# Running expert 0 of a top-2 mixture densely over all tokens, and the other seven through sorted slots

**Profiler page.** One profiled execution on the slowest core, in us unless ns is written; L12 is line 12 of the kernel. 1 busy time (PEld: TensorE's weight loads), 2 busy tenths in 40 slices (PEclk: granted clock), 3 DMA queues, 4 the chain that ended last, 5 costly groups with the idle time before them and its releaser, 6 DMA issues.

```text
span 150.2 us, 2708 instructions
## 1 busy us (share of the span) xinstructions
PE 109.2 (73%) x751; PEld 88.7 (59%) x751; DVE 83.0 (55%) x347; ACT 55.6 (37%) x145; POOL 87.9 (59%) x123
## 2 busy tenths in 40 slices
PE   6897799999999997634993999999799696000000
PEld 2277698989999896523341789679669485000000
DVE  0489798686877868455501277557455560601551
ACT  3060577785966747035000522542451431000000
POOL 4580634386776777757750047777777777777000
PEclk9999999999999999965599999999999999755555
DMA  1699991314334151435317833652562611119466
GB/s 38 207 235 361 355 269 33 107 57 149 113 84 148 38 161 40 141 108 160 97 54 188 293 118 77 210 177 64 190 172 71 197 37 37 48 50 299 106 251 240
DMA packets 16658, 21.69 MB, mean 144 GB/s; under 512 B 2560, under 2 KB 11290, under 8 KB 16518
## 3 DMA queue, kind: packets, MB, share of 16 engines
q1 hardware_dynamic: 13478, 15.71, 34.7%
q0 software_dynamic: 2304, 4.27, 8.7%
q10 hardware_dynamic: 864, 1.57, 3.0%
HBM read 10.32 MB, written 11.75 MB: 147 GB/s over the span
## 4 chain that ended last, share of the span: by engine, by line
issue 31%; POOL 27%; DMA 12%; PE 11%; DVE 10%; POOLq 3%; ACT 1%; SPq 1%; DVEq 1%
POOL slots L463 12%; POOL chosen L532 9%; DMA chosen<-result,dst 4%; PE outp L1108 3%; PE gu L1097 3%; DMA picked<-chosen 3%; DMA xs<-slots 2%; POOL rstd L450 2%; DMA x_all<-in_L_attn_x_dram 2%; DMA slots<-rows,slot_i 2%; POOL rstd L410 1%; DVE prod L770 1%; POOLq L67 1%; PE outp L977 1%; PE turned L1089 1%
## 5 line engine op out<-in xcount | busy, mean ns | idle before, releaser
L532 POOL DMA_INDIRECT chosen<-result,dst x40 | 39.0, 975 | 22.6 <-DVE result L910 12.6
L463 POOL DMA_INDIRECT slots<-rows,slot_i x32 | 31.6, 988 | 15.1 <-issue 11.6
L641 ACT ACTIVATE hidden<-gu,b1T 128x256 f32<-128x256 f32 (+1 forms) x32 | 16.5, 528 | 37.3 <-PE gu L1097 36.2
L1108 PE MATMUL outp<-we_sb,hidden 128*128 128x128 f32 x160 | 19.5, 276 | 0.0
L1108 PEld LDWEIGHTS outp<-we_sb,hidden 128*128 128x128 f32 x160 | 18.8, 192 | 0.6
L1097 PE MATMUL gu<-xsT,we_sb 128*128 128x256 f32 (+1 forms) x64 | 18.6, 434 | 0.0
L889 DVE COPY xsT<-turned 128x256 f32<-128x256 f32 (+1 forms) x16 | 7.2, 486 | 18.9 <-PE turned L1089 18.9
L967 PE MATMUL gu<-xnT_high,w_high 128*128 128x256 f32 x56 | 17.4, 310 | 0.0
L977 PE MATMUL outp<-w_sb,prod 128*128 128x128 f32 x128 | 16.1, 279 | 0.0
L968 PE MATMUL gu<-xnT_rest,w_high 128*128 128x256 f32 x56 | 15.8, 282 | 0.0
L969 PE MATMUL gu<-xnT_high,w_rest 128*128 128x256 f32 x56 | 15.8, 282 | 0.0
(11 more groups left out here) (132 smaller groups left out, 178.2 us busy)
## 6 DMA issues: line engine op xcount, KB each, us to landing
slots<-blank SPq DMA_DIRECT2D x1, 2640.0 KB, 9.6
xs<-slots SPq DMA_DIRECT2D x7, 330.0 KB, 3.1
rows_kept<-rows SPq DMA_DIRECT2D x8, 264.0 KB, 2.2
we_sb<-in_L_ffn_w_dram SPq DMA_DIRECT2D x16, 128.0 KB
x_rows<-x_all SPq DMA_DIRECT2D x16, 64.0 KB
x_own<-x_rows SPq DMA_DIRECT2D x1, 1024.0 KB, 7.0
w_sb<-in_L_attn_w_dram SPq DMA_DIRECT2D x3, 256.0 KB, 3.6
x_all<-in_L_attn_x_dram SPq DMA_DIRECT2D x4, 160.0 KB, 3.8
```

Source lines behind the costliest of these rows:

```text
L463: pool.indirect_dma_start(slots, bass.IndirectOffsetOnAxis(ap=slot_i[:, c, n:n + 1], axis=0), rows[:, c % NR, m, k, :], None, bounds_check ...
L532: pool.indirect_dma_start(chosen, bass.IndirectOffsetOnAxis(ap=dst[:, q, j:j + 1], axis=0), result[:, q, j, :], None, bounds_check=T * TOP ...
L641: act.activation(hidden[:, f, lo:hi], hid_ps[:, 2 * n + f, 0:hi - lo], ACT.Gelu, bias=b1T[:, bass.ds(NEF * e + f, 1)]).then_inc(hid_ready, 1)
L1108: mm = pe.matmul(eo_ps[:, n, j - lo, :], hidden[:, f, j * P:(j + 1) * P], we2_sb[:, q, f, :], start=(f == 0), stop=(f == NEF - 1))
```

**Old kernel.**

| | us |
|---|---|
| time, median of 3 (lowest to highest) | 152.34 (150.89 to 154.36) |
| the profiled execution, its own time | 152.14 |
| span of its profile | 150.2 |
| TensorE busy | 109.2 (73%) |
| GpSimd busy | 87.9 (59%) |
| VectorE busy | 83.0 (55%) |
| ScalarE busy | 55.6 (37%) |
| loading and turning slots starts (first transpose of expert 0) | 81.03 |
| first and last scatter of results start | 88.29 and 138.18 |

**Computes.**

```python
# attention block: chunks of 64 positions of all 4 sequences, one after the other
out = fast_weight(x_chunk, a0, a1, a2)     # (silu(x a0) * (x a2)) a1
chunk_loss = mean((out - x_chunk) ** 2)
a0, a1, a2 = (a * (1 - 0.001 * chunk_loss) for a in (a0, a1, a2))
...
x = x + attention(layernorm(x))
# mixture: E = 8, K = 2, D = 128, F = 256, cap = 640
probs = softmax(xf @ router_w + router_b);  topk_p, topk_i = top_k(probs, 2)
topk_p = topk_p / topk_p.sum(-1)
keep = rank_in_expert < cap
h = gelu(buf @ w1[e] + b1[e]);  eo = h @ w2[e] + b2[e]
out[token] += eo * where(keep, topk_p, 0)
x = x + mixture(layernorm(x))
```

**Patch.** Expert 0 leaves the loop. After attention, its two products run over all eight chunks of tokens in the order of attention (`dense_up`, `dense_gelu`, `dense_down`, `dense_bias`); the result, times a gate for each token (zero where expert 0 was not picked or its capacity is exceeded), is added to `x1_all` in SBUF by `dense_add`. The loop runs over seven experts, so 35 result scatters stand where 40 stood. The 32 scatters to slots stay. `chosen` is set to zero by one DMA at the start, since rows that belong to expert 0 are no longer written. The residual rows, stored during attention before, are stored by four DMAs between the slot loads of the second and the third sparse expert, and read back there. The 30 matmuls that kept TensorE busy ahead of the loop go, and the choice of chunk 6's experts stands ahead of the last chunk's normalisation.

```diff
...
+    SPARSE = E - 1
...
                 step(1, 1, 0)
-                with eng.Fori(0, n // 2 - 1) as i:
+                with eng.Fori(0, (n - 3) // 2) as i:
                     step(2 * i + 2, 0, i + 1)
                     step(2 * i + 3, 1, i + 1)
-            return run
-        def by_expert_ahead(step):
-            def run(eng, n):
-                step(0, 0, 0)
-                step(1, 1, 0)
-                with eng.Fori(0, n // 2 - 2) as i:
-                    step(2 * i + 2, 0, i + 1)
-                    step(2 * i + 3, 1, i + 1)
-                step(n - 2, 0, n // 2 - 1)
-                step(n - 1, 1, n // 2 - 1)
+                step(n - 1, 0, n // 2)
             return run
...
         def last_expert(e):
-            return isinstance(e, int) and e == E - 1
+            return isinstance(e, int) and e == SPARSE - 1
...
             if n < 2:
-                eng.wait_ge(result_sent[0], 16 * NJ * (E // 2))
-                eng.wait_ge(result_sent[1], 16 * NJ * (E // 2 - 1))
+                for q in range(2):
+                    eng.wait_ge(result_sent[q], 16 * NJ * (SPARSE // 2))
             lo, hi = PIECES[n]
...
             if n < 2:
-                eng.wait_ge(result_sent[1], 16 * NJ * (E // 2))
+                eng.wait_ge(result_sent[0], 16 * NJ * (SPARSE // 2 + 1))
             lo, hi = PIECES[n]
...
             def load_expert(e, q):
-                sp.dma_start(we1_sb[:, q], we1[bass.ds(e, 1)].rearrange("o d f -> (o d) f")).then_inc(we_loaded[q], 16)
-                sp.dma_start(we2_sb[:, q], we2[bass.ds(e, 1)].rearrange("o (f p) d -> p (o f) d", p=P))\
+                sp.dma_start(we1_sb[:, q], we1[bass.ds(e + 1, 1)].rearrange("o d f -> (o d) f")).then_inc(we_loaded[q], 16)
+                sp.dma_start(we2_sb[:, q], we2[bass.ds(e + 1, 1)].rearrange("o (f p) d -> p (o f) d", p=P))\
                     .then_inc(we_loaded[q], 16)
+            sp.dma_start(dense_w1[:, :], we1[0]).then_inc(dense_w, 16)
+            sp.dma_start(dense_w2[:, :, :], we2[0].rearrange("(f p) d -> p f d", p=P)).then_inc(dense_w, 16)
             load_expert(0, 0)
...
+            sp.wait_ge(zeros_made, 1)
+            sp.dma_start(chosen.rearrange("(r p i) d -> p r (i d)", p=P, i=8),
+                         zeros[:, :].rearrange("p (o d) -> p o d", o=1).to_broadcast([P, TOP * T // (8 * P), 8 * P]))\
+                .then_inc(chosen_zero, 16)
...
                     .then_inc(rows_stored[c % NR], 16)
-                sp.wait_ge(x1_ready, c + 1)
-                for h in range(2):
-                    sp.dma_start(x1_rows[h::2, c * CHUNK:(c + 1) * CHUNK, :].rearrange("m s d -> s m d"),
-                                 x1_all[h * CHUNK:(h + 1) * CHUNK, c, :, :]).then_inc(x1_stored, 16)
...
             def load_slots(e, q, pairs):
-                if not isinstance(e, int):
+                if pairs_before(e):
                     sp.wait_ge(xsT_in_psum, 2 * e - 2)
                     sp.wait_ge(xs_read, 2 * e - 2)
-                rows_of = slots[bass.ds(e * T, CAP), :].rearrange("(p j) r -> p j r", j=NJ)
+                rows_of = slots[bass.ds((e + 1) * T, CAP), :].rearrange("(p j) r -> p j r", j=NJ)
                 begin = 0
...
                 sp.dma_start(xs[:, q, begin:NJ], rows_of[:, begin:NJ, :]).then_inc(xs_loaded[q], 16)
-                if not isinstance(e, int):
+                if pairs_before(e):
                     sp.wait_ge(eo_in_psum, 2 * e - 2)
                     load_expert(e, q)
-                elif e == 1:
-                    sp.wait_ge(x1_stored, 32 * NC)
+                elif not first(e):
+                    sp.wait_ge(dense_added, NC * NM)
+                    sp.wait_ge(eo_in_psum, 1)
+                    for b in range(B):
+                        part = slice((b % 2) * CHUNK, (b % 2 + 1) * CHUNK)
+                        sp.dma_start(token_rows(x1_rows, b), x1_all[part, :, b // 2, :]).then_inc(x1_stored, 16)
+                    sp.wait_ge(x1_stored, 16 * B)
                     sp.dma_start(x1_own[:, :, :], x1_rows.rearrange("b s d -> (b s) d").rearrange("(p i) d -> p i d", i=NT))\
...
-            by_expert(load_slots)(sp, E)
+            by_expert(load_slots)(sp, SPARSE)
...
             rstd_of(2)
+            pool.memset(zeros[:, :], 0.0).then_inc(zeros_made, 1)
...
                     pool.wait_ge(rows_sent[r], 16 * NM * TOP * (NC // NR))
-                for n in range(T * TOP // CAP + 1):
-                    lo, hi = n * CAP, min((n + 1) * CAP, T * TOP)
-                    k = (hi - lo) // P
-                    pool.dma_start(chosen[lo:hi, :].rearrange("(p j) d -> p j d", j=k), blank[:, 0:k, 0:P])\
-                        .then_inc(cleared, 16)
-                pool.wait_ge(cleared, 16 * (T * TOP // CAP + 1))
                 for r in range(NR):
...
+            pool.wait_ge(chosen_zero, 16)
...
-            by_expert(send)(pool, E)
+            by_expert(send)(pool, SPARSE)
...
                 act.wait_ge(zT_in_psum, c + 1)
-                act.copy(zT[:, :], zT_ps).then_inc(zT_ready, 1)
+                act.copy(zT_all[:, c, :], zT_ps).then_inc(zT_ready, 1)
...
                 act.wait_ge(gap_ready, c + 1)
-                act.activation(half_tanh[:, :], gap[:, :], ACT.Tanh, scale=0.5).then_inc(tanh_ready, 1)
+                act.activation(half_tanh[:, c, :], gap[:, :], ACT.Tanh, scale=0.5).then_inc(tanh_ready, 1)
                 act.wait_ge(tanh_ready, c + 1)
                 for k, sign in enumerate((0.5, -0.5)):
-                    act.activation(rows[:, c % NR, :, k, GATE], half_tanh[:, :], ACT.Copy, scale=sign, bias=0.5)\
+                    act.activation(rows[:, c % NR, :, k, GATE], half_tanh[:, c, :], ACT.Copy, scale=sign, bias=0.5)\
                         .then_inc(meta_ready, 1)
...
                     norm_x(c + 3)
+                if c == NC - 1:
+                    act.preload_act_table(ACT.Gelu)
                 turn_z(c - 1)
...
                 chunk(c)
-            weigh(NC - 2)
-            turn_z(NC - 1)
-            address(NC - 1)
-            weigh(NC - 1)
-            act.preload_act_table(ACT.Gelu)
+            def dense_gelu(c):
+                act.wait_ge(dense_hid_in_psum, NEF * (c + 1))
+                for f in range(NEF):
+                    act.activation(dense_hidden[:, c, f, :], dense_hid_ps[:, c % 2, f, :], ACT.Gelu,
+                                   bias=b1T[:, f:f + 1]).then_inc(dense_hid_ready, 1)
...
             act.wait_ge(b1_ready, 1)
+            weigh(NC - 2)
+            dense_gelu(0)
+            dense_gelu(1)
+            turn_z(NC - 1)
+            address(NC - 1)
+            dense_gelu(2)
+            weigh(NC - 1)
+            for c in range(3, NC):
+                dense_gelu(c)
...
                         act.activation(hidden[:, f, lo:hi], hid_ps[:, 2 * n + f, 0:hi - lo], ACT.Gelu,
-                                       bias=b1T[:, bass.ds(NEF * e + f, 1)]).then_inc(hid_ready, 1)
-            by_expert(experts)(act, E)
+                                       bias=b1T[:, bass.ds(NEF * (e + 1) + f, 1)]).then_inc(hid_ready, 1)
+            by_expert(experts)(act, SPARSE)
...
                         .then_inc(s_sq_ready, 1)
-                if last:
-                    normalise_last()
-                if c > 0:
+                if c > 0 and not last:
                     choose(c - 1)
...
                 chunk(c)
+            choose(NC - 2)
+            gap_of(NC - 2)
+            index_of(NC - 2)
             pick_of(NC - 2)
...
+            normalise_last()
             place(NC - 2)
...
+            def dense_bias(c):
+                dve.wait_ge(dense_out_in_psum, c + 1)
+                dve.tensor_tensor(dense_biased[:, c], dense_out_ps[c % 2], b2_sb[:, 0:1].to_broadcast([P, NM, P]), ALU.add)\
+                    .then_inc(dense_biased_ready, 1)
+            dve.wait_ge(b_exp, 32)
+            dense_bias(0)
+            dense_bias(1)
...
+            dve.wait_ge(tanh_ready, NC)
+            first_is, second_is = pick_all[:, :, :, 0, 0], pick_all[:, :, :, 1, 0]
+            dve.tensor_tensor(either[:, :, :], first_is, second_is, ALU.add).then_inc(dense_gate_step, 1)
+            dve.tensor_tensor(differ[:, :, :], first_is, second_is, ALU.subtract).then_inc(dense_gate_step, 1)
+            dve.wait_ge(dense_gate_step, 2)
+            dve.scalar_tensor_tensor(out=tilted[:, :, :], in0=differ[:, :, :], scalar=0.5, in1=half_tanh[:, :, :],
+                                     op0=ALU.mult, op1=ALU.mult).then_inc(dense_gate_step, 1)
+            dve.wait_ge(dense_gate_step, 3)
+            dve.scalar_tensor_tensor(out=ungated[:, :, :], in0=either[:, :, :], scalar=0.5, in1=tilted[:, :, :],
+                                     op0=ALU.mult, op1=ALU.add).then_inc(dense_gate_step, 1)
+            dve.wait_ge(dense_gate_step, 4)
+            dve.scalar_tensor_tensor(out=dense_gate[:, :, :], in0=rank_ps[:, :, :, 0], scalar=CAP - 0.5,
```

(86 more changed lines are left out.)

**Predicted.** GpSimd's scatters were taken to bound the kernel: 6.4 us saved, but the dense expert and the sync queue's stores and reload put the last scatter at 141.3, 3.1 us later than 138.18. Forecast 155.5 us, range 150.0 to 159.0.

**Outcome.** Slower: a run takes 3.4% more time than it did.

The changed kernel takes 156.56 us (median of four, 156.45 to 158.07) against 152.12 us for the kernel before measured beside it: a ratio of 1.0338, with a 95% interval of 1.0254 to 1.0423. It is slower by over 2%. The profiled execution of the changed kernel took 158.07 us, 1.5 us above the median, so differences between the two profiles come out a little larger than those between medians.

The account below looks back on a forecast made before the run.

Parts of the forecast that it names:

- GpSimd sets the pace; five scatters fewer save 6.4 us: GpSimd from first expert to last scatter: forty nearly gapless scatters at 1.28 us, five taken away, 6.4 us saved.
- The dense expert delays the first scatter by 3.5 us: VectorE ahead of the loop: about 9 us of added work in a 7.85 us gap, partly hidden; first results 3.5 us later.
- The rank matmuls: Start of VectorE's last chain ahead of the loop: claimed some 3 us later, behind dense matmuls and GELUs.
- The stores begin near 90 us and take about 6: Sync queue, after the first expert's output: four 256 KB residual stores from about 90 us, taking about 6 us.
- the reload, 7.0 before, and the third sparse expert's slots follow, landing near 100: Sync queue behind the stores: 1 MB reload, 7.0 us before the change, then the third expert's tokens, landing near 100 us.
- The sum: Sync queue path: stores from about 90 us taking about 6, slots landing near 100, second expert's first scatter near 104.
- The second expert's first scatter comes near 104, the last of all at 141.3: GpSimd in the loop: scatter near 104 instead of 98, then 29 steps of 1.28 us; last scatter 3.1 us later.
- The other side: Stores and reload overlap the token load, or dense work hides fully: only 3 us delay against 6.4 saved, 149 us.

**Why the prediction was right: the saving was eaten on the sync queue.**

**The main cause.** The kernel became 3.4% slower because the 1 MB of residual rows is now stored and read back on the sync queue between the slot loads of the second and the third sparse expert (one of the seven left in the loop), behind a wait for the first expert's output. TensorE turns the third expert's slots ahead of the second expert's output product, in program order, so the second expert's results wait for these slots, and GpSimd, which sets the pace of the loop, stands idle for 10.18 us. Moving only the stores and the reload behind the last slot loads took the changed kernel from 156.56 to 144.79 us, 0.9565 of the kernel before. Giving the kernel before only these stores, with the same waits and reload, cost it 9.9 us in the one execution measured and made the same pause of 10.18 us. The prediction named this path, and it is right for that reason; the sizes along it were off both ways.

**GpSimd sets the pace; five scatters fewer save 6.4 us.** Right. With the stores and the reload behind the last slot loads GpSimd runs from 88.70 to 132.13 us with no gap over 0.31, at 1.28 us a scatter. Its last scatter comes 6.05 us earlier than in the kernel before although its first comes 0.41 later, and the time is 6.3 us less (144.79 against 151.09).

**The dense expert delays the first scatter by 3.5 us, through VectorE, whose first copy of tokens moves from 81.58 to about 86.** Wrong in size and in mechanism. The first scatter was 1.84 us late, and the first copy came at 82.75. The rank matmuls came 1.3 us later, not 3 (72.81 against 71.53 for the operation that reads them), and VectorE had finished the dense adds at about 82.8, so that the copy of the second half of the first expert's tokens was not late at all. Nearly all of the 1.84 us is TensorE's: its first eight products in the loop took 4.08 us instead of 2.37, at a granted clock of 0.58 of full. With six warming matmuls put ahead of the loop they took 2.39 us and the first scatter was back at 88.39 us.

**The stores begin near 90 us and take about 6; the reload, 7.0 before, and the third sparse expert's slots follow, landing near 100.** Right in mechanism, with terms that were off. The sum leaves 4 us behind the stores for the reload and the slots together, though a reload of 7.0 us behind 96 would by itself end at 103. In the trace the stores began at 88.36, 1.6 us earlier than forecast, since the first expert was less late. From there to the last landing at 95.50 it was 7.1 us. The reload took 5.0, the slots were asked for only 0.8 us behind its issue, and they landed at 101.47, 6.0 us behind the stores. When the stores stayed in place and only the wait for their landing and the reload were moved behind the last slot loads, the pause of GpSimd was 6.39 us instead of 10.18 in the one profile taken, so these two make 3.8 us of it. How the rest divides between the stores and the wait for the first output ahead of them, no run shows.

On that wait, the Trainium skill's page DMA: Bandwidth & Descriptors, section "Two DMAs through the same engine are not ordered", says that a DMA which reads what an earlier one wrote has to be issued after the earlier one's semaphore has arrived, and that sharing a queue does not replace this. The kernel keeps to this, and the trace shows the reload issued at 95.51, right behind the landing at 95.50; no run here leaves the wait out. What the trace adds is that everything SyncE has to issue later waits too, here the slots. The same page of the Trainium skill, section "Queues, rings and completion order", says that on each DMA engine descriptors are consumed in the order of the ring. The trace fits this: the slots landed in 5.2 us behind the reload and in 5.3 behind the stores, against a median of 3.1 for the slot loads of the changed kernel. No run here separates the order of the ring from the sharing of the DMA engines.

**The second expert's first scatter comes near 104, the last of all at 141.3.** Right in direction, low by 2.4 us and 2.8 us: they came at 106.40 and 144.11. The 2.4 us are made up of stores that began 1.6 earlier than forecast, took 1.1 longer, slots that landed 2.0 later behind them than forecast, and a way from the turn of the slots (101.52) to the scatter that took 4.9 us where the sum leaves 4. In the kernel before the same way, from the turn at 90.29 until the result was weighted at 92.91, took 2.62 us, and a waiting GpSimd starts 0.88 us after that (87.41 to 88.29 for its first scatter). The excess is mostly TensorE's: it had stood idle for 9.20 us, and the twenty output products took 4.47 us instead of 2.40, at a granted clock of 0.50 between 101.5 and 106.4 us. This was not in the sum. That the first expert was forecast too late hid a part of what was missing behind it, which is luck. The remaining 0.4 us are 0.6 of longer steps of GpSimd behind the pause, less 0.2 since 104 and 29 steps of 1.28 make 141.1. The last scatter came 5.93 us later than before where 3.1 were forecast, and the two profiled executions differ by as much (158.07 and 152.14 us). So the forecast of 155.5 us lies nearer to the median of 156.56 than its path lies to the traced one.

**The other side: 149 us if the stores and the reload overlap the slot load, or if the dense work hides fully.** The first did not happen: even with the wait for landing and the reload out of the way, GpSimd's pause was 6.1 us over the usual gap. The second would not have been enough: with six warming matmuls ahead of the loop the first scatter came at 88.39 us, as in the kernel before, and the time was 155.10 us, because the pause stayed.

**What to carry to other kernels.**

A transfer that no one needs soon can still be the most expensive instruction of a loop when its issuing engine waits for it ahead of a load that everyone needs; ask of each wait on a DMA queue what is issued behind it. Look then for whether an in-order engine ties the current result to that load: here the next expert's turn stood ahead of the current expert's output, and turned a late prefetch into a stop of the pace-setting engine. Moving the stores and the reload behind the last of the slot loads was worth 11.8 us, more than the 6.4 us of scatters that the change saved.

**What the hardware showed unexpectedly.**

TensorE's clock fell behind short gaps. In the changed kernel TensorE worked until 80.80 us and then had gaps of 0.72, 0.27 and 0.56 us before the first expert's up products at 83.31, which ran mostly at 1.2 GHz (0.58 of full). In the kernel before it had longer gaps, of 1.25 and 1.30 us, in the same place, behind 30 long warming matmuls in bfloat16, and kept 2.4 GHz. With six such matmuls (1.46 us) put between the dense products and the loop the changed kernel kept it too: the up products took 2.39 us instead of 4.08. The Trainium skill's page TensorE: Matmul & The Clock Gate, section "Part 1: The HAM clock gate", says that the clock is set by how busy TensorE has been; the clock of 0.50 after 9.20 us of idleness agrees with it. Why the fp32 products of the dense expert ahead of the short gaps did not hold the clock, no run here separates: the six matmuls differ from them in type and width, and they also close the first two gaps.
